# State groups 2 and 3 generated ahead of direct group 0; the lag coefficients behind the first powers; one copy of V on VectorE

### Which function is being tuned?

```python
# layer 0: a convolution per head h (64 heads, N = 64 modes) with a generated kernel
dt = exp(log_dt);  A = -exp(log_A_real) + 1j * A_imag;  dtA = A * dt[:, None]
Ct = C * (exp(dtA) - 1) / A
K = 2 * einsum('hn,hnl->hl', Ct, exp(dtA[:, :, None] * arange(1024))).real
y = irfft(rfft(x, 2048) * rfft(K, 2048))[..., :1024] + x * D[:, None]
x = x + y * (arange(1024) < length[:, None])
# layer 1: a linear layer, with one of 32 low-rank adapters for each sample
x = x + x @ W.T + b + 2 * (x @ A[slot]) @ B[slot]
```

### What was edited?

The order of generation becomes 2, 3, 0, 4, 5, 1, 6, 7. On TensorE the V and the states of group 3 come ahead of direct group 0's rows, those of group 4 ahead of the first direct product, and group 5's states ahead of the last; three filler products are dropped there, and 18 before the first V become 13. VectorE makes the lag coefficients between the pieces of group 3's powers, and copies group 3's V in place of ScalarE. The order of loads follows.

```diff
@@ -40,8 +40,7 @@
 SLOTS = 32
 NT = B // 2
 
-WARM = 18
-WARM_GAP = 3
+WARM = 13
 PI = 3.141592653589793
 TWO_PI = 6.2831850
 ROUND = 12582912.0
@@ -260,7 +259,7 @@
         PB = (1, 1, 0, 2, 3, 4, 1, 0)
         STEPS = 5 * (ND - 2)
 
-        GEN = (2, 0, 3, 4, 5, 1, 6, 7)
+        GEN = (2, 3, 0, 4, 5, 1, 6, 7)
         gen_at = {q: k for k, q in enumerate(GEN)}
 
         KS = (0, 2, 3, 4, 5, 1, 6, 7)
@@ -335,18 +334,18 @@
             sp.dma_start(kdir[:, 0:Q], zero).then_inc(zeros_stored, 16)
             sp.dma_start(kpad[:, :, 0:Q].rearrange("u c q -> (u c) q"), zero).then_inc(zeros_stored, 16)
             load_x(3)
+            load_x(4)
             load_x(0)
-            load_x(4)
             load_x(5)
             sp.wait_ge(zeros_stored, 32)
             store_rows(0)
             for i in range(4):
                 load_window(i)
+            load_toep(2)
+            load_toep(3)
             load_x(6)
             load_window(4)
             load_window(5)
-            load_toep(2)
-            load_toep(3)
             load_window(6)
             load_window(7)
             load_x(7)
@@ -533,23 +532,21 @@
                 pe.matmul(psV[:, 0, 0:256], cst[:, C_EYE:C_EYE + P], cst[:, 0:256], start=True, stop=True)
             make_v(2, 0)
             inject(2)
-            make_k_direct(0, 2)
-            for _ in range(WARM_GAP):
-                pe.matmul(psY[:, 1, 0:256], cst[:, C_EYE:C_EYE + P], cst[:, 0:256], start=True, stop=True)
-            make_v(3, 1)
+            make_v(3, 0)
             inject(3)
+            make_k_direct(0, 3)
             make_k(2, 3)
-            make_k(3, 3)
+            make_v(4, 2)
+            inject(4)
+            make_k(3, 4)
+            make_k(4, 4)
             direct(0, 0)
-            make_v(4, 3)
             direct(0, 1)
-            inject(4)
-            make_k(4, 4)
+            make_v(5, 4)
             direct(0, 2)
-            make_v(5, 4)
-            direct(0, 3)
             inject(5)
             make_k(5, 5)
+            direct(0, 3)
             make_k_direct(1, 5)
             outputs(2)
             outputs(3, range(0, 3))
@@ -713,40 +710,38 @@
             act.wait_ge(lam_args, 2)
             act.activation(tmp[:, 8 * H:12 * H], tmp[:, 8 * H:12 * H], ACT.Sin, scale=TWO_PI).then_inc(act_param, 1)
             sines(2)
-            turns(0)
+            turns(3)
+            turns(0, range(0, 4))
+            sines(3)
+            copy_v(2)
+            turns(0, range(4, G))
+            copy_u(2)
             act.wait_ge(lag_args, 2)
             act.activation(lag_arg[:], lag_arg[:], ACT.Sin, scale=TWO_PI).then_inc(lag_act, 1)
-            turns(3, range(0, 4))
             sines(0)
-            copy_v(2)
-            turns(3, range(4, G))
-            turns(4, range(0, 2))
-            sines(3)
-            turns(4, range(2, 6))
+            turns(4)
+            copy_u(3)
+            sines(4)
             k_rows(0)
-            copy_u(2)
-            turns(4, range(6, G))
-            copy_v(3)
-            sines(4)
-            copy_u(3)
             k_rows(2)
+            turns(5, range(0, 4))
+            copy_v(4)
+            turns(5, range(4, G))
+            copy_u(4)
             k_rows(3)
-            turns(5)
+            k_rows(4)
+            sines(5)
+            turns(1)
             take_y(0, 0)
-            copy_v(4)
-            sines(5)
             take_y(0, 1)
-            copy_u(4)
-            turns(1)
-            k_rows(4)
             turns(6)
-            take_y(0, 2)
             copy_v(5)
             sines(1)
+            take_y(0, 2)
             turns(7)
-            take_y(0, 3)
             copy_u(5)
             k_rows(5)
+            take_y(0, 3)
             k_rows(1)
             take_y(2, 0)
             take_y(2, 1)
@@ -975,7 +970,6 @@
             wh = col(12, 3)
             dve.wait_ge(dve_step, turned)
             rounded = mark(dve.tensor_scalar(wh, args[:, 0:3 * H], ROUND, -ROUND, ALU.add, ALU.add))
-            lag0 = mark(dve.tensor_scalar(lag_turn[:, 0, :], freq[:, 0:HD], float(Q), ROUND, ALU.mult, ALU.add))
             dve.wait_ge(dve_step, rounded)
             turned = mark(dve.tensor_tensor(args[:, 0:3 * H], args[:, 0:3 * H], wh, ALU.subtract))
             few = decay[:, 0:HD].unsqueeze(2).to_broadcast([P, HD, ND])
@@ -984,7 +978,6 @@
             dve.wait_ge(dve_step, turned)
             dve.tensor_scalar(args[:, 3 * H:4 * H], args[:, 2 * H:3 * H], 0.5, None, ALU.mult).then_inc(lam_args, 1)
             dve.wait_ge(edge_made, 2 * NPB + 1)
-            lag1 = mark(dve.tensor_scalar(lag_turn[:, 1, :], lag_turn[:, 0, :], -ROUND, None, ALU.add))
             wrap(2)
 
             om, em1 = col(15), col(16)
@@ -994,22 +987,14 @@
 
             dve.wait_ge(act_param, 1)
             om_made = mark(dve.tensor_scalar(om, tanh, -1.0, 1.0, ALU.mult, ALU.add))
-            dve.wait_ge(dve_step, lag1)
-            lag2 = mark(dve.scalar_tensor_tensor(lag_turn[:, 2, :], freq[:, 0:HD], float(Q), lag_turn[:, 1, :],
-                                                 ALU.mult, ALU.subtract))
             dve.wait_ge(two_c, 3)
             den_made = mark(dve.reciprocal(den, den))
             dve.wait_ge(dve_step, om_made)
             om_made = mark(dve.reciprocal(om, om))
-            dve.wait_ge(dve_step, lag2)
-            lag1 = mark(dve.tensor_tensor(lag_arg[:, 1], lag_turn[:, 2, :].unsqueeze(2).to_broadcast([P, HD, ND]), lags,
-                                          ALU.mult))
             dve.wait_ge(dve_step, om_made)
             em_made = mark(dve.scalar_tensor_tensor(em1, tanh, 2.0, om, ALU.mult, ALU.mult))
             mark(dve.scalar_tensor_tensor(wr, wr, 2.0, den, ALU.mult, ALU.mult))
             w_made = mark(dve.scalar_tensor_tensor(wi, wi, 2.0, den, ALU.mult, ALU.mult))
-            dve.wait_ge(dve_step, lag1)
-            lag0 = mark(dve.tensor_scalar(lag_arg[:, 0], lag_arg[:, 1], 0.25, None, ALU.add))
             magnitude(2)
 
             dve.wait_ge(act_param, 3)
@@ -1018,8 +1003,6 @@
             ni_made = mark(dve.scalar_tensor_tensor(ni, em1, 1.0, s_th, ALU.add, ALU.mult))
             dve.wait_ge(dve_step, sq_made)
             cos_made = mark(dve.tensor_scalar(cosm, sq, -2.0, 1.0, ALU.mult, ALU.add))
-            dve.wait_ge(dve_step, lag0)
-            lag_round = mark(dve.tensor_scalar(lag_whole[:], lag_arg[:], ROUND, -ROUND, ALU.add, ALU.add))
             dve.wait_ge(dve_step, cos_made)
             cos_made = mark(dve.tensor_tensor(cosm, em1, cosm, ALU.mult))
             dve.wait_ge(dve_step, ni_made)
@@ -1027,8 +1010,6 @@
             mark(dve.tensor_tensor(m4, ni, wr, ALU.mult))
             dve.wait_ge(dve_step, cos_made)
             nr_made = mark(dve.scalar_tensor_tensor(nr, sq, -2.0, cosm, ALU.mult, ALU.add))
-            dve.wait_ge(dve_step, lag_round)
-            dve.tensor_tensor(lag_arg[:], lag_arg[:], lag_whole[:], ALU.subtract).then_inc(lag_args, 1)
             dve.wait_ge(dve_step, nr_made)
             mark(dve.tensor_tensor(m1, nr, wr, ALU.mult))
             products = mark(dve.tensor_tensor(m3, nr, wi, ALU.mult))
@@ -1042,26 +1023,46 @@
             dve.tensor_tensor(coef[N:P, :, 1], m2[N:P, :], m1[N:P, :], ALU.subtract).then_inc(coef_ready, 1)
             rotation(2)
             powers(2)
+            lag0 = mark(dve.tensor_scalar(lag_turn[:, 0, :], freq[:, 0:HD], float(Q), ROUND, ALU.mult, ALU.add))
+            wrap(3)
+            dve.wait_ge(dve_step, lag0)
+            lag1 = mark(dve.tensor_scalar(lag_turn[:, 1, :], lag_turn[:, 0, :], -ROUND, None, ALU.add))
+            magnitude(3)
+            dve.wait_ge(dve_step, lag1)
+            lag2 = mark(dve.scalar_tensor_tensor(lag_turn[:, 2, :], freq[:, 0:HD], float(Q), lag_turn[:, 1, :],
+                                                 ALU.mult, ALU.subtract))
+            rotation(3)
+            dve.wait_ge(dve_step, lag2)
+            lag1 = mark(dve.tensor_tensor(lag_arg[:, 1], lag_turn[:, 2, :].unsqueeze(2).to_broadcast([P, HD, ND]), lags,
+                                          ALU.mult))
+            powers(3)
+            dve.wait_ge(dve_step, lag1)
+            lag0 = mark(dve.tensor_scalar(lag_arg[:, 0], lag_arg[:, 1], 0.25, None, ALU.add))
             wrap(0)
+            dve.wait_ge(dve_step, lag0)
+            lag_round = mark(dve.tensor_scalar(lag_whole[:], lag_arg[:], ROUND, -ROUND, ALU.add, ALU.add))
+            dve.tensor_scalar(d_dir[:], d_sb[:, 0:ND_DIR, :], cst[:, C_FIRST:C_FIRST + 1], None,
+                              ALU.mult).then_inc(d_dir_ready, 1)
+            dve.wait_ge(dve_step, lag_round)
+            dve.tensor_tensor(lag_arg[:], lag_arg[:], lag_whole[:], ALU.subtract).then_inc(lag_args, 1)
+            magnitude(0)
+            for half in range(2):
+                dve.wait_ge(v_made, 2 + half + 1)
+                dve.wait_ge(u_ready, half + 1)
+                dve.tensor_copy(vin[:, 4 * half:4 * half + 4, :].rearrange("p c s -> p (c s)"),
```

(12 more changed lines are left out.)

### What did one profiled run look like?

How to read it: one execution, slowest core, us unless ns; L and a number is a source line. 1 busy time by engine, 2 the same in 40 slices (tenths; PEclk the granted TensorE clock), 3 DMA queues, 4 the chain that set the end, 5 groups by cost and what they waited for, 6 DMA issues and landing times.

```text
span 340.5 us, 5471 instructions
## 1 busy us (share of the span) xinstructions
PE 319.4 (94%) x1866; PEld 269.2 (79%) x1866; DVE 265.1 (78%) x439; ACT 130.8 (38%) x237; POOL 4.6 (1%) x18
## 2 busy tenths in 40 slices
PE   0698999999999989789999999999999999999996
PEld 0586999999999979668878788787788788788784
DVE  6998799799999987789579489399399399398440
ACT  5989758955333367212311311211211231132011
POOL 0400000000000000000000000000000000000000
PEclk9999999999999999999999999999999999999999
DMA  7901996049826544034233223232333323323011
GB/s 233 418 20 21 346 301 206 0 124 404 280 82 229 171 147 117 0 94 154 77 108 123 82 103 123 92 122 93 100 121 113 114 91 108 123 88 119 10 62 62
DMA packets 23595, 45.81 MB, mean 135 GB/s; under 512 B 2764, under 2 KB 13468, under 8 KB 22174
## 3 DMA queue, kind: packets, MB, share of 16 engines
q1 hardware_dynamic: 23362, 45.37, 39.7%
q10 hardware_dynamic: 220, 0.28, 0.2%
HBM read 37.15 MB, written 8.50 MB: 134 GB/s over the span
## 4 chain that ended last, share of the span: by engine, by line
PE 79%; DVE 15%; ACT 2%; issue 2%; DMA 1%; DVEq 0%; ACTq 0%
PE psU L606 18%; PE psU L597 17%; PE psU L592 16%; PE psY L490 7%; PE psU L447 5%; PE psY L520 3%; PE psV L433 3%; PE psY L525 3%; PE psY L579 2%; PE psU L610 2%; DVE st L927 1%; DVE sx L925 1%; DVE sa L922 1%; DVE sx L924 1%; DVE st L930 1%
## 5 line engine op out<-in xcount | busy, mean ns | idle before, releaser
L812 ACT ACTIVATE res<-psU 128x512 f32<-128x512 f32 x32 | 19.2, 599 | 136.1 <-PE psU L610 136.1
L606 PE MATMUL psU<-w_lo,xs_hi 128*128 128x512 f32 x256 | 64.9, 395 | 0.0
L597 PE MATMUL psU<-w_hi,xs_lo 128*128 128x512 f32 x256 | 64.4, 398 | 0.0
L592 PE MATMUL psU<-w_hi,xs_hi 128*128 128x512 f32 x256 | 62.4, 395 | 2.0 <-ACT xs_hi L830 2.0
L592 PEld LDWEIGHTS psU<-w_hi,xs_hi 128*128 128x128 f32 x256 | 47.9, 187 | 14.0 <-issue 2.3
L606 PEld LDWEIGHTS psU<-w_lo,xs_hi 128*128 128x128 f32 x256 | 48.1, 188 | 11.7
L597 PEld LDWEIGHTS psU<-w_hi,xs_lo 128*128 128x128 f32 x256 | 47.3, 187 | 12.6 <-issue 1.6
L490 PEld LDWEIGHTS psY<-x,window 128*128 128x128 f32 x256 | 36.4, 191 | 1.6 <-issue 0.8
L490 PE MATMUL psY<-x,window 128*128 128x256 f32 (+7 forms) x256 | 37.7, 307 | 0.0
L1174 DVE COPY h_sum<-psY 32x128 f32<-32x128 f32 x16 | 4.5, 279 | 38.2 <-PE psY L579 38.0
L1143 DVE TENSOR_TENSOR zt<-x,mask 128x1024 f32 (+1 forms) x15 | 30.0, 2003 | 0.5
(11 more groups left out here) (140 smaller groups left out, 377.6 us busy)
## 6 DMA issues: line engine op xcount, KB each, us to landing
x<-xT SPq DMA_DIRECT2D x8, 1024.0 KB, 9.5
window<-kdir SPq DMA_DIRECT2D x16, 512.0 KB, 5.6
xt<-xB SPq DMA_DIRECT2D x16, 512.0 KB, 3.3
out<-res SPq DMA_DIRECT2D x32, 256.0 KB, 2.0
toep<-kpad SPq DMA_DIRECT2D x6, 512.0 KB, 8.3
w_raw<-wT SPq DMA_DIRECT2D x1, 2048.0 KB, 16.0
w_raw<-wT SPq DMA_DIRECT2D x2, 1024.0 KB, 4.7
a_raw<-loraA SPq DMA_DIRECT2D x32, 64.0 KB, 1.8
```

The costliest lines, as they stand in the source:

```text
L592: pe.matmul(acc[:, cols], xs_hi[u][:, c, :], w_hi[:, c, cols], start=(c == 0), stop=False)
L597: pe.matmul(acc[:, cols], xs_lo[u][:, c, :], w_hi[:, c, cols], start=False, stop=False)
L606: pe.matmul(acc[:, cols], xs_hi[u][:, c, :], w_lo[:, c, cols], start=False, stop=False)
L812: act.activation(res[u][:, 512 * half:512 * half + 512], psU[:, 4 * u + 2 * half:4 * u + 2 * half + 2, :].rearrange("p a f -> p (a f)"), A ...
```

### How long did it take before?

| | |
|---|---|
| median of 3 runs | 342.23 us (342.21 to 342.51) |
| the profiled execution, its own time | 342.31 us |
| its span | 340.5 us |
| TensorE (PE) busy | 319.4 us, 94% of the span |
| VectorE (DVE) busy | 265.1 us, 78% |
| ScalarE (ACT) busy | 130.8 us, 38% |
| granted clock of TensorE | 1.00 in every stretch that was read |
| the chain of work that ended last | PE 79%, DVE 15%, ACT 2%, issue 2%, DMA 1% |

### What was predicted before the run?

TensorE was taken to bound the kernel from 37 to 67 us. Its first direct product near 44.3 us against 42.7 is 1.6 us late, about 1.4 with some mis-sized: 343.6 us, range 341.9 to 345.8.

### Faster or slower?

Run time went up by 1.3%.

The changed kernel took 346.47 us (median of four runs, 345.33 to 349.23) against 342.37 us before, a ratio of 1.0129 with a 95% interval of 1.0093 to 1.0164. It is 4.1 us slower; the prediction had 343.6 us with a range up to 345.8.

A forecast was written before the change was run, and what follows sets the result against it.

The forecast's parts named there:

- after the first direct product nothing could give time back: TensorE is busy 30.00 of 30.00 us from 37 to 67 us, so nothing behind can give time back.
- The clock: A longer idle stretch of TensorE might lower its clock; only the upper end of the range, 345.8 us, holds that.
- idles about 3 us from 34: TensorE idles about 3 us from 34 us, as the first direct products now stand behind group 4's V product.
- The order of the work on the engines: With VectorE full and group 4's work ahead, the first direct product comes 1.6 us late, about 1.4 if partly mis-sized.
- group 4's powers were to end at 36.5 to 37.3 us: On VectorE, group 4's powers, which ended at 35.4 us before, end at 36.5 to 37.3 us.
- the sum of 1.87, 0.9, 3.11 and 1.1 us: From 37.3 us: V product, first half's copy, state product, two groups' rows; first direct product near 44.3 us.
- the old order: The order before the change, with group 4's V, states and rows counted in, reaches the first direct product at 42.7 us.
- the first V product: On TensorE, it starts near 20.9 instead of 21.8 us, as six small lag-coefficient operations leave VectorE ahead of the first powers.
- The two copies of V on VectorE: Two copies of V, 1.16 us as ScalarE does them, are added to VectorE's work due before group 4's powers.
- The strongest way to a faster kernel: VectorE closes its old idle time, group 4's powers are done by 35 us: 341.3 us; chance of faster 0.17.

### Why was the prediction wrong?

The predicted direction was right and its size wrong: 1.2 us slower than before was forecast (343.6), 4.1 us slower was measured (346.47), outside the range of 341.9 to 345.8. The main cause of the loss is the new order. The early matrix work of group 4 now stands ahead of the first direct products and waits for VectorE, while the rows that feed the transfers come out 6 us later (ScalarE takes those of group 0 at 35.6 us in place of 29.2, those of group 3 at 44.6 in place of 38.4). SyncE's new order puts a Toeplitz tile (shifted copies of group 3's rows, 512 KB) and 1 MB of x ahead of two windows, and with the late rows these loads collide with the windows. Three costs come from it, and the runs put a size on each.

- The jam in the transfers, the largest single term and the step of the prediction that failed. It said that after the first direct product nothing could give time back, and took for granted that nothing would be lost there either: a wait of TensorE for windows stands in its sum at nothing. The load of group 3's Toeplitz tile waited for a store of 4 KB that took 3.73 us, so the tile and the x behind it went out at 49.01 and 49.42 us. Windows 4 and 5, whose buffers the first direct product frees near 49.3 us, were issued from 50.04 us on and took 7.2 and 8.3 us to land, and TensorE waited 1.46 us for the first of them. With these windows ahead of tile and x, and on ScalarE the sine of group 5 ahead of a store that waits, they landed in 4.1 and 5.3 us, TensorE did not wait, and the kernel took 344.09 us: 2.4 us of the 4.1. The traces show 1.5 us of this as the window wait; the rest is only argued, from the lower clocks of the changed kernel's other runs, and the share of the sine was not measured alone.
- The clock, of which the prediction only said that the upper end of its range held it. TensorE's idle 3.0 us were forecast ("idles about 3 us from 34", measured 34.0 to 37.0), but not that the granted clock would then fall to 0.51, so that group 4's V took 3.65 us in place of 2.02. In the traces this costs 0.7 us at the first direct product. Filling the idle stretch with six products without use, on top of the better order of loads, took off another 0.74 us (343.35). Filling it alone took off only 0.3 us (346.21), as the windows still landed late. Neither of the two differences is clear of noise by its intervals.
- The order of the work on the engines, which was what the prediction priced. Its sum was sound: group 4's powers were to end at 36.5 to 37.3 us and ended at 36.9, and with the clock held up TensorE reached the first direct product 7.0 us behind the end of the powers, as the sum of 1.87, 0.9, 3.11 and 1.1 us has it. That the changed kernel reached it at 44.64 us, where 44.3 was forecast and 42.7 would have been the old order, is partly luck: the sum had started from 37.3 us, the late end of its own range, and the low clock, which it left out, filled the difference. With the clock held up, the product started at 43.67 us, so the order by itself costs 1.0 us, not 1.6. The 1.1 us by which the kernel with the better order of loads and the six products without use stays above the one before (343.35 against 342.24) agrees with it. That it is VectorE which sets this term is read from the wait of the V product on the powers in every trace, and no run removed it.

Of the smaller steps: the first V product was to start at 20.9 us in place of 21.8, with six operations of the lag coefficients moved behind the first powers (they are seven), and started at 21.4; half of the miss is an offset of 0.24 us that this execution had from its start on, and the rest gaps between dependent operations that the moved ones had filled. The two copies of V on VectorE took 1.29 us of its time where ScalarE had taken 1.16 us. They stand in the chain that leads to group 4's powers, as the prediction said, but with them given to ScalarE VectorE waited 1.43 us for a sine behind them, and group 4's V started 0.8 us later still. The strongest way to a faster kernel, powers of group 4 by 35 us, was not near.

The clock also goes with the spread of the changed kernel's runs, which lie 3.9 us apart: mean clocks of 0.984, 0.985, 0.990 and 0.995 belong to 349.23, 346.99, 345.33 and 345.94 us, in order but for the last two. A mean of 0.984 over 347.4 us is 11 us at half clock (0.016 x 347.4 / 0.5), three times the 3.4 us that the profiled run shows near 37 us. Which stretches these were isn't in a trace of the changed kernel, and stays open; kernels close to it showed one near 21 us (group 2's V in 3.53 us behind 2.16 us idle) and one at the start of layer 1 (granted clock 0.57).

### What carries over to other kernels?

When work is moved ahead of a stage that is fed through DRAM, follow the stage's transfers in their queue as well as the engines: a load that waits for a late store holds back the loads behind it, and they can then collide with one that an engine needs. Look also at what else such a load waits for, as the buffers that it fills: here SyncE stood some 8 us at one load and that delayed the windows' issue by 0.7 us at most; the loads released just ahead of them cost more. Where a stretch of idle time on TensorE is forecast, price the work behind it at half clock too, and then ask whether another wait hides a part of that cost: such a cost shows in full only when the other wait has been removed as well.

### What was not expected of the hardware?

- A store of 4 KB took 3.73 us from issue to landing while windows and a Toeplitz tile were loaded at up to 422 GB/s; at 36.3 us, with the transfers otherwise idle, four stores of 8 KB each were issued, and the windows that wait for all of them 2.5 us after the first. The Trainium skill, "DMA: Bandwidth & Descriptors" (Queues, rings and completion order), says that each DMA engine takes turns, packet by packet, between the queues that have work for it; a small store on ScalarE's queue that is slowed, but not stopped, by SyncE's loads agrees with that.
- The same program lost its clock in some executions and not in others: with the six products without use and the better order of loads, seven of ten runs took 343.2 to 343.4 us and three 344.4 us, where the profiled one ran its first V product at 3.53 us. The Trainium skill, "TensorE: Matmul & The Clock Gate" (What's actually happening), says that the monitor of activity runs freely and isn't set back when a kernel starts, so that the point of change varies from run to run; the two groups of times agree, though two of the seven faster runs also had a mean clock of 0.995.
- TensorE stands idle for 1.97 us ahead of layer 1's first pass in all these kernels. In five of the eight profiles the granted clock stayed at 1.00 behind it. In the other three it fell; that of the kernel with ScalarE's copy shows (stretch in us; busy us of PE, PEld, DVE, ACT, POOL; clock, DMA share, GB/s):

```profile
142.00:146.00 4.00, 4.00 (x12) 3.10 (x11) 3.90 (x5) 0.00 (x0) 0.00 (x0) 0.57 0.00 0
```
